# A third unrolled width, 288 columns, for the expert loop of a perceiver block

### What does this kernel compute?

```python
# T = 1024, H = 512, I = 1408, E = 8, K = 2
logits = x @ gate_w
top_v, top_i = jax.lax.top_k(logits, K)
top_p = jax.nn.softmax(top_v, axis=-1)
combine = jnp.zeros((T, E), x.dtype).at[jnp.arange(T)[:, None], top_i].add(top_p)
g = jnp.einsum('th,ehi->tei', x, Wg)
u = jnp.einsum('th,ehi->tei', x, Wu)
d = jnp.einsum('tei,eih->teh', jax.nn.silu(g) * u, Wd)
expert_out = jnp.einsum('te,teh->th', combine, d)
shared = jax.nn.silu(x @ Sg) * (x @ Su) @ Sd
return (expert_out + shared).reshape(b, s, h)
```

### What does the change do?

The table's row 3 gets three values in place of two: 0 up to 256 rows, 1 up to 288, 2 above. TensorE has a third unrolled body, of 288 columns, between the others. In it the third tile of the down products has 32 rows in place of 64. The other engines' work stays at 320.

```diff
+    JWIDTHS = (JLESS, JLESS + 32, JR)
...
-            link(dve.tensor_scalar(job_t, job_n, float(JLESS), None, ALU.is_gt))
+            link(dve.tensor_scalar(job_t, job_n, float(JWIDTHS[0]), None, ALU.is_gt))
+            link(dve.scalar_tensor_tensor(job_t, job_n, float(JWIDTHS[1]), job_t, ALU.is_gt, ALU.add))
...
             def down(j, c, width):
                 pe.wait_ge(h_low, j * NI + c + 1)
-                for t, (at, rows) in enumerate(JTILES[0:-(-width // P)]):
+                for t, (at, most) in enumerate(JTILES[0:-(-width // P)]):
+                    rows = min(most, width - at)
                     for a, b in PARTS:
...
-                width_no = job_value(pe, 3, j, 1)
+                width_no = job_value(pe, 3, j, len(JWIDTHS) - 1)
                 pe.wait_ge(xgT_low, (j + 1) * JT)
-                for no, width in enumerate((JLESS, JR)):
+                for no, width in enumerate(JWIDTHS):
                     with pe.If(width_no == no):
                         for c in range(NI):
                             gate_up(j, c, width)
```

### Where does the old version spend its time?

How to read it: one execution, slowest core, us unless ns; L and a number is a source line. 1 busy time by engine, 2 the same in 40 slices (tenths; PEclk the granted TensorE clock), 3 DMA queues, 4 the chain that set the end, 5 groups by cost and what they waited for, 6 DMA issues and landing times.

```text
span 1357.2 us, 20512 instructions
## 1 busy us (share of the span) xinstructions
PE 1244.1 (92%) x6638; PEld 974.9 (72%) x6639; DVE 921.7 (68%) x1418; ACT 721.5 (53%) x1736; POOL 190.4 (14%) x249
## 2 busy tenths in 40 slices
PE   4899999989899898989957999999999999999993
PEld 2477776867677676767834455688999898898893
DVE  5133349999898998989898984335556546466664
ACT  2355557667676767767663721234445434455552
POOL 5000000000000000000000006773101010110111
PEclk9999999999999999999977999999999999999997
DMA  6011021200202011020123006656757655577673
GB/s 230 18 40 28 17 90 28 89 19 24 90 16 89 25 47 57 15 89 17 63 75 116 1 0 218 138 116 105 203 154 203 197 149 165 139 198 230 183 206 66
DMA packets 157868, 134.10 MB, mean 99 GB/s; under 512 B 30210, under 2 KB 131892, under 8 KB 155636
## 3 DMA queue, kind: packets, MB, share of 16 engines
q1 hardware_dynamic: 150148, 120.00, 30.2%
q0 software_dynamic: 7664, 13.38, 4.6%
HBM read 118.37 MB, written 12.87 MB: 97 GB/s over the span
## 4 chain that ended last, share of the span: by engine, by line
PE 81%; DVE 11%; issue 3%; ACT 3%; POOL 0%; DMA 0%; DVEq 0%; ACTq 0%; POOLq 0%
PE K L1466 13%; PE K L1474 12%; PE T L1647 11%; PE K L1647 10%; PE S L1655 8%; PE S L1484 4%; PE Y L1511 3%; PE S L1537 3%; PE R L1580 2%; PE Y L1655 2%; PE K L1420 2%; DVE work L852 2%; PE T L1452 2%; PE T L1528 2%; PE Y L1512 2%
## 5 line engine op out<-in xcount | busy, mean ns | idle before, releaser
L1095 DVE TENSOR_TENSOR w_part<-ffn,w_part 128x1536 fp32r<-128x1536 f32 x91 | 159.8, 1756 | 90.7 <-ACT w_part L1370 90.2
L1466 PE MATMUL K<-work 128*128 128x257 f32 x768 | 181.8, 394 | 0.0
L1474 PE MATMUL K<-work 128*128 128x512 f32 x384 | 170.0, 592 | 0.0
L1258 ACT ACTIVATE work<-work 128x124 f32<-128x124 f32 x512 | 157.6, 390 | 17.8 <-DVE work L858 12.3
L1466 PEld LDWEIGHTS K<-work 128*128 128x128 f32 x768 | 147.8, 198 | 24.8 <-ACT work L1221 3.4
L1647 PE MATMUL T<-xgT,w_part 128*128 128x256 f32 (+1 forms) x1056 | 157.2, 298 | 5.5 <-DVE xgT L1101 3.3
L1647 PEld LDWEIGHTS T<-xgT,w_part 128*128 128x128 f32 x1056 | 148.4, 190 | 18.6 <-issue 8.3
L1647 PE MATMUL K<-xgT,w_part 128*128 128x256 f32 (+1 forms) x1056 | 156.1, 297 | 0.0
L1370 ACT CAST w_part<-ffn 128x1536 fp32r<-128x1536 f32 x91 | 134.0, 1475 | 28.4 <-PE Y L1655 26.7
L1647 PEld LDWEIGHTS K<-xgT,w_part 128*128 128x128 f32 x1056 | 146.9, 191 | 0.0
L858 DVE TENSOR_TENSOR_SCAN work<-work 128x2048 f32<-128x2048 f32 x32 | 141.4, 4418 | 0.9 <-ACT work L1258 0.3
(11 more groups left out here) (208 smaller groups left out, 1864.0 us busy)
## 6 DMA issues: line engine op xcount, KB each, us to landing
ffn<-in_L_ffn_Wg SPq DMA_DIRECT2D x91, 256.0 KB, 3.0
ffn<-in_L_ffn_Wu SPq DMA_DIRECT2D x91, 256.0 KB, 3.3
ffn<-in_L_ffn_Wd SPq DMA_DIRECT2D x91, 256.0 KB, 3.8
work<-bc_scratch SPq DMA_DIRECT2D x16, 1024.0 KB, 4.7
work<-in_ctx SPq DMA_DIRECT2D x32, 384.0 KB, 3.3
ffn<-slot_rows SPq DMA_DIRECT2D x9, 768.0 KB, 4.5
x_sb<-in_x SPq DMA_DIRECT2D x2, 1024.0 KB, 6.8
work<-qT SPq DMA_DIRECT2D x128, 16.0 KB, 1.9
```

The lines of the kernel that those rows point to most:

```text
L1095: dve.tensor_tensor(w_part[:, c % WS, 1, :, :], w_raw[:, c % WS, :, :], w_part[:, c % WS, 0, :, :], ALU.subtract).then_inc(w_low, 1)
L1258: act.activation(later(decay[:, n, :]), later(dt[:, m, :]), ACT.Exp, scale=A_sb[:, m, n:n + 1]).then_inc(decay_ready, 1)
L1466: ins = mm(KV[m % 2][:, 0:N], k_w_sb[:, c, m * P:(m + 1) * P], ctxT[:, p, c, 0:N], start=(c == 0), stop=(c == CB - 1))
L1474: ins = mm(KV[n % 2][:, :], ctxT[:, p, c, n * P:(n + 1) * P], v_w_sb[:, c, :], start=(c == 0), stop=(c == CB - 1))
```

### How long did it take before?

| what | value |
|---|---|
| time, median of three | 1357.07 us |
| the profiled execution's own time | 1358.97 us |
| its span | 1357.2 us |
| TensorE busy | 1244.1 us, 92% |
| VectorE busy | 921.7 us, 68% |
| ScalarE busy | 721.5 us, 53% |
| mean granted TensorE clock | 0.967 of full speed |
| chain that ended last | 81% TensorE, 11% VectorE, 3% issue, 3% ScalarE |

### What was predicted before the run?

The prediction took TensorE to be the limit where the change acts. Three jobs gaining 3.5 us each, less 0.2 us for the vector operation, made 10.3 us saved, giving 1346.8; it predicted 1347 us, range 1342.5 to 1354.

### Faster or slower?

The edit cost 5.9% of the run time.

The kernel with the third body took 1435.96 us (median of four runs, 1434.20 to 1444.03) against 1358.05 us before in the same comparison: a ratio of 1.0592, 95% interval 1.0554 to 1.0630. It is 78 us slower. The profiled execution took 1444.03 us, its span is 1442.3 us, so between the two profiles 85.1 us are to be explained.

What follows compares the result with a forecast made beforehand.

Steps and rivals of the forecast that it cites:

- the list of what the change adds: Added cost: one vector operation in the job table, about 0.2 us, delaying the shared hidden product for which TensorE idles.
- TensorE is the limit in the loop, and narrower work shortens it: Gate and up matmuls of jobs with 257 to 288 rows: 0.32 us saved per chunk, 3.5 us per job.
- The third tile of the down products: Down products: 32 rows in place of 64 save nothing, being stationary columns while the moving side stays 512 columns.
- Three of the four wide jobs hold at most 288 rows: Jobs at 320 columns: three of four taken to fit 288, from a mean of 256 rows; 3 x 3.5 us gained.
- The vector operation costs about 0.2 us: Job table on VectorE: one added operation, about 0.2 us, counted because TensorE idles 0.73 us for the shared hidden product.
- The way to slower: Entries into bodies: no job fits, seven later entries each wait 2.17 us, plus 0.2, giving 1372 us; slower had chance 0.07.

Runs made afterwards that it cites:

- a loop of 1,946 instructions: Against the kernel before: three used widths, the 288 and 320 jobs sharing one copy of the first four chunks and the job's end; 1372.47 us, ratio 1.0112.

### Why was the prediction wrong?

The prediction was 1347 us, with a range of 1342.5 to 1354; the kernel took 1435.96 us, against 1358.05 before.

**The main cause of the outcome** is the length of TensorE's code, not the work in it. The third unrolled body took the expert loop from 1,471 to 2,236 instructions. With that body present and never executed, so that the arithmetic was that of the kernel before, the kernel took 1441.05 us, as slow as with the change. With that unused body cut to three of its eleven chunks, so that every comparison and branch was still there, it took 1369.28 us. In the kernel after the change, from the second job on, TensorE waited 6.5 to 23.6 us at six of seven entries into a body, 86.8 us in sum over the seven, while instructions were fetched again: 87 packets came on the instruction queue in place of 32, nine of them in a round of the loop whose code had all run before. In the kernel before, the same round passes with none.

**The failed step** is the list of what the change adds. It named one vector operation of 0.2 us and gave the program's length no term. The term measured 84.1 us more of waits at the entries, and some 12.7 us more, the remainder of the account, after them: there TensorE's clock was granted at 0.54 to 0.68 in the first 5 to 7 us of five jobs.

**TensorE is the limit in the loop, and narrower work shortens it.** That held. Neighbouring chunks stood 5.23 us apart at 288 columns and 5.59 at 320; the first job took 60.71 us in place of 64.56, a gain of 3.85 us where 3.5 was put. The third tile of the down products, with 32 rows in place of 64, saved nothing, as the prediction had it: its matmuls took 394 and 392 ns. With two bodies only, 256 and 288 (the rows beyond 288 of one job left out), the kernel took 1346.96 us, 0.85% less than the kernel before.

**Three of the four wide jobs hold at most 288 rows.** That was a guess from the mean of 256 rows a job, and by luck it held: 396 of the 528 gate matmuls that had 320 columns had 288 after, which is three jobs of 132.

**The vector operation costs about 0.2 us.** It held: TensorE's wait for VectorE ahead of the shared hidden product was 0.73 and 0.74 us in the two kernels without the operation and 0.96 or 0.97 us in the five with it.

**The way to slower** (slower had a chance of 0.07) was that no job fits the new width and that entries into a body wait because the program is longer. The waits were named rightly and mis-sized; three jobs did fit, so the waits don't need that condition. It took 2.17 us, what the first entry waited in the kernel before, for each of the seven later ones, 15.2 us in sum; they waited 86.8. The 2.17 us was the price of a near first jump, to code some 700 instructions behind the loop's head. With a short unused body in between the first jump went some 935 instructions on and waited 12.60 us.

**What the earlier profile could have told.** From 1124 us on, while four jobs ran, the kernel before fetched no instructions at all, after 11 packets since 868 us: the loop was held. That is a state which more code can end. The Trainium skill, in "Runtime: NRT & Kernel Launch", section "Instruction fetch mechanics", gives TensorE an instruction memory of 128 KiB, 2,048 instructions, refilled in blocks of 16 KiB, and says that a taken branch to code outside the window that is held has to fetch it before execution goes on. The traces agree with the size: packets of 16.4 KB; a loop of 1,946 instructions whose last two rounds fetched none and waited 1.0 us for VectorE alone, and one of 2,236 that waited 14 us at the same step. An estimate from that section of the Trainium skill is 8.7 blocks for 2,236 instructions; the round from 1305 to 1370 us moved 9 packets. The same section of the Trainium skill speaks of a window of only two pages. By it the 1,471 instructions of the kernel before, an estimated 5.7 blocks, would have had to be fetched again in each round; the trace shows no packet there, and the measurement decides.

**What stays open.** Which blocks are dropped first, and why the step from the loop's last body round to its first waits only 0.4 us (0.3 and 0.7 us with the unused body) while all other later entries wait 6.5 us or more, was not tried. Nor is the limit narrowed further than between 1,946 and 2,236 instructions. In these runs the jump back to the loop's head, and the one past the bodies not taken, grow with the loop's length, and no run tells the length of these jumps from the length of the loop as the cause.

### What carries over to other kernels?

Before you unroll one more variant into a loop, count the loop's instructions on that engine, those never executed included, and look at the instruction queue in the later rounds: if it is silent, the loop is held, and the new code can end that. A variant worth 4 us a job cost 12.4 us an entry here, on average over the seven later entries. Putting 288 columns in the place of 320, with no third body, gave a ratio of 0.9915, but left out rows; a kernel that covers them was not tried. Sharing parts of the bodies did not pay here either: with three widths and 1,745 instructions, the wide bodies sharing seven of eleven chunks, the gain of 4.3 us was given back to waits of issue (4.5 us more), most of it at the jump over the copy not used.

### What did the runs show of the hardware that was not expected?

- Code that is never executed costs time: an unused body of 765 instructions made the kernel 6.0% slower, one of 231 instructions 0.8% (interval 0.5 to 1.1%).
- A first jump to code never run cost more the further it went: 0.26 to 2.76 us over some 700 instructions (five kernels), 12.60 us over 935 and 14.56 us over 1,470 (the kernels with the short and the full unused body, one profile each).
- A wait for instructions is paid twice: after 14.65 us of it, TensorE worked 6.9 us at a granted clock of 0.56, and that job was 2.2 us longer than its like in the kernel before.
